# A two-layer graph network: third buffers in the histogram and the first layer, low parts on GpSimd, and the mending of rows moved into the attention layer's block

### What is the reference?

```python
src, dst: 206250 edges over 6250 nodes, sorted by dst; 2 relation types; D = 64, 4 heads of 16
# layer 0
h = relu(layernorm(x))
score = sigmoid(concat(h[src], relation_emb[edge_type]) @ att_w + att_b)
aggr = segment_sum(score * h[dst], src, 6250)
x = x + tanh(aggr @ W_w.T + W_b)
# layer 1
h = relu(layernorm(x))
keys, queries, values = per-head linear maps of h
W_k, W_v = two small networks of edge_attr (softplus(.) - log 2 between two linear layers)
qk = sum(queries[src] * (lin(W_k * keys[dst])), axis=-1)      # one number an edge and head
alpha = segment_softmax(qk, src)
aggr = segment_sum(alpha * lin(W_v * values[dst]), src, 6250)
out = x + lin(softplus(lin(h) + aggr) - log 2)
```

### What does the change do?

The histogram's loops are written out and use three buffers of one-hot matrices instead of two. In `relation_layer` the buffers become three, the DVE's order is changed so that the next chunk's base subtraction and remainder stand beside this chunk's one-hot matrix, and from chunk 16 on the low part is subtracted by GpSimd. The comparison of rows between partitions (`peer`, `no_peer`, `heir`, `is_last`) moves to the end of `relation_nodes`, and the rest of the mending from `attention_nodes` to the end of `attention_layer`; the last chunk's products are made in two parts (20 tiles, then 6), and its last scan and its packing in two halves. The code for unsorted input, which these inputs do not take, is left out here, and so is the removal of the old mending.

```diff
         tile, bank, sem = helpers(k, ctx)
         src_i, dst_i, typ_i, tmp_i = (tile(n, [P, NT], I32) for n in ("src_i", "dst_i", "typ_i", "tmp_i"))
+        k.lo_hot.append(tile("lo_hot2", [P, P, T], BF16))
...
         zeros = tile("zeros", [P, P], BF16)
-        turned = [tile(f"turned{a}", [P, COLS, P], BF16) for a in range(3)]
+        turned = [tile(f"turned{a}", [P, COLS, P], BF16) for a in range(2)]
+        turned.append(tmp_i[:, 0:COLS * P // 2].bitcast(BF16).rearrange("p (j c) -> p j c", c=P))
...
 
-        def pairs(eng, body, first, end):
-            with eng.Fori(first, end) as i:
+        def pairs(body, first, end):
+
+            for i in range(first, end):
                 body(i)
 
...
                 def body(i):
-                    for b in range(2):
-                        pe.wait_ge(s_hot, 4 * i + 2 * b + 2)
+                    for n in (2 * i, 2 * i + 1):
+                        b = n % 3
+                        pe.wait_ge(s_hot, 2 * n + 2)
                         for t in range(T):
                             last = nc.tensor.matmul(counts[:, 0:HI], k.lo_hot[b][:, :, t], k.hi_hot[b][:, :, t], start=False, stop=False)
                         last.then_inc(s_counted, 1)
 
                 pe.wait_ge(s_set, ZEROS)
...
                     hot.begin(i)
-                    for b in range(2):
-                        wait(dve, s_counted, 2 * i + b - 1)
-                        onehots(k, hot, bass.ds(i * 2 * T + b * T, T), b)
+                    for n in (2 * i, 2 * i + 1):
+                        wait(dve, s_counted, n - 2)
+                        onehots(k, hot, bass.ds(n * T, T), n % 3)
                     hot.end()
 
                 body(0)
...
     nc = k.nc
...
         tile, bank, sem = helpers(k, ctx)
...
         got = tile("got_r", [P, T, D])
-        rel = [tile(f"rel{b}", [P, T], BF16) for b in range(2)]
-        lo = [tile(f"lo_r{b}", [P, P, T], BF16) for b in range(2)]
-        high = [tile(f"high{b}", [P, T, D], BF16) for b in range(2)]
-        rest = [tile(f"rest_r{b}", [P, T, D]) for b in range(2)]
-        low = [tile(f"low{b}", [P, T, D], BF16) for b in range(2)]
+        rel = [tile(f"rel{b}", [P, T], BF16) for b in range(B)]
+        lo = [tile(f"lo_r{b}", [P, P, T], BF16) for b in range(B)]
+        high = [tile(f"high{b}", [P, T, D], BF16) for b in range(B)]
+        rest = [tile(f"rest_r{b}", [P, T, D]) for b in range(B)]
...
 
-            return second[:, m * S2:(m + 1) * S2, :].rearrange("p s (e c) -> p (s e) c", e=SUPER)
+            return second[:, m * S2:(m + 1) * S2, :].rearrange("p s (e c) -> p (s e) c", e=SUPER)[:, :, DST:REC]
+
+        def by_gpsimd(n):
+
+            return n >= FIRST_BY_GPSIMD
+
+        def lowest(eng, b, tiles):
+
+            mid = rest[b][:].rearrange("p t d -> p (t d)").bitcast(BF16).rearrange("p (t d e) -> p t d e", d=D, e=2)
+            return eng.tensor_tensor(low[b][:, 0:tiles, :], rest[b][:, 0:tiles, :], mid[:, 0:tiles, :, 1], ALU.subtract)
 
         with nc.Block() as block:
             @block.sync
             def _(sp):
                 def body(i):
-                    for b in range(2):
-                        wait(sp, s_rest, 2 * i + b - 1)
+                    for n in (2 * i, 2 * i + 1):
+                        wait(sp, s_lo, n - B + 1)
                         for e in range(SUPER):
-                            sp.dma_start(rec[b][:].rearrange("p (s e) c -> p s e c", e=SUPER)[:, :, e, DST:REC],
-                                         records_v[bass.ds(i * 2 + b, 1), :, :, e, DST:REC].rearrange("n p s c -> (n p) s c")).then_inc(s_rec[b], 16)
+                            sp.dma_start(rec[n % B][:].rearrange("p (s e) c -> p s e c", e=SUPER)[:, :, e, :],
+                                         records_v[n:n + 1, :, :, e, DST:REC].rearrange("n p s c -> (n p) s c")).then_inc(s_rec[n % B], 16)
 
                 each(body)
...
                 def way(slow):
+                    for h in range(SECOND):
+                        straddling(h)
                     if not slow:
-                        pool.sem_inc(k.s_passed, 1)
+                        for n in range(FIRST_BY_GPSIMD, CHUNKS + SECONDS):
+                            pool.wait_ge(s_lo, n + 1)
+                            lowest(nc.gpsimd, n % B, T if n < CHUNKS else tiles2).then_inc(s_split[n % B], 1)
                         return
                     each(body)
...
 
-                def add(n, b, tiles, to):
+                def add(n, tiles, to):
+                    b = n % B
                     pe.wait_ge(s_high, n + 1)
...
-                        copy(2 * i + b, b, rec[b][:], T)
+                    for n in (2 * i, 2 * i + 1):
+                        copy(n, rec[n % B][:], T)
 
                 each(body)
                 for m in range(SECONDS):
...
+                def relative(n, of, base, tiles):
+                    return v.tensor_tensor(rel[n % B][:, 0:tiles].rearrange("p (s e) -> p s e", e=SUPER), of[:, :, SRC - DST].rearrange("p (s e) -> p s e", e=SUPER),
+                                           bc(base, 2, SUPER), ALU.subtract)
+
+                def one_hots(n, tiles):
+                    return v.tensor_tensor(lo[n % B][:, :, 0:tiles], k.iota_b[:, :, 0:tiles], bc(rel[n % B][:, 0:tiles], 1, P), ALU.is_equal)
+
+                def remainder(n, of, tiles):
+                    dve.wait_ge(s_high, n + 1)
+                    v.tensor_tensor(rest[n % B][:, 0:tiles, :], of[:, :, H0 - DST:REC - DST], high[n % B][:, 0:tiles, :], ALU.subtract)
+
+                def arrived(n):
+                    if n < CHUNKS:
+                        dve.wait_ge(s_rec[n % B], 16 * SUPER * (n // B + 1))
+                    else:
+                        dve.wait_ge(s_second, 16 * SECOND)
+
...
+                def entered(n):
+                    of, base, tiles = place(n)
+                    arrived(n)
+                    wait(dve, s_lo, n - B + 1)
+                    relative(n, of, base, tiles).then_inc(s_in, 1)
+
+                def way(slow):
                     if slow:
...
-                    wait(dve, s_used, n - 1)
-                    c.mark(v.tensor_tensor(rel[b][:, 0:tiles].rearrange("p (s e) -> p s e", e=SUPER), of[:, :, SRC].rearrange("p (s e) -> p s e", e=SUPER),
-                                           bc(base, 2, SUPER), ALU.subtract))
-                    c.wait()
-                    dve.sem_inc(s_in, 1)
-                    c.mark(v.tensor_tensor(lo[b][:, :, 0:tiles], k.iota_b[:, :, 0:tiles], bc(rel[b][:, 0:tiles], 1, P), ALU.is_equal))
-                    dve.wait_ge(s_high, n + 1)
-                    v.tensor_tensor(rest[b][:, 0:tiles, :], of[:, :, H0:REC], high[b][:, 0:tiles, :], ALU.subtract).then_inc(s_rest, 1)
-                    dve.wait_ge(s_rest, n + 1)
-                    mid = rest[b][:].rearrange("p t d -> p (t d)").bitcast(BF16).rearrange("p (t d e) -> p t d e", d=D, e=2)
-                    c.wait()
-                    v.tensor_tensor(low[b][:, 0:tiles, :], rest[b][:, 0:tiles, :], mid[:, 0:tiles, :, 1], ALU.subtract).then_inc(s_split, 1)
-                def way(slow):
...
-                    def body(i):
-                        c.begin(i)
-                        for b in range(2):
-                            n = 2 * i + b
-                            split(n, b, rec[b][:], k.base1[:, bass.ds(n * TS, TS)], T, slow, lambda: dve.wait_ge(s_rec[b], 16 * SUPER * (i + 1)))
-                        c.end()
-                    each(body)
-                    c.turn, c.n = PAIRS, 0
-                    for m in range(SECONDS):
-                        split(CHUNKS + m, m % 2, second_rows(m), k.base2[:, 1 + m * S2:1 + (m + 1) * S2], tiles2, slow,
-                              lambda: dve.wait_ge(s_second, 16 * SECOND))
+                        for n in range(CHUNKS + SECONDS):
+                            unsorted(n)
+                        return
+                    entered(0)
+                    remainder(0, rec[0][:], T)
+                    for n in range(CHUNKS + SECONDS):
+                        tiles = place(n)[2]
+                        more = n + 1 < CHUNKS + SECONDS
+                        if more:
+                            entered(n + 1)
+                        dve.wait_ge(s_in, n + 1)
+                        wait(dve, s_used, n - B + 1)
+                        one_hots(n, tiles).then_inc(s_lo, 1)
+                        if not by_gpsimd(n):
+                            dve.wait_ge(s_lo, n + 1)
+                            lowest(v, n % B, tiles).then_inc(s_split[n % B], 1)
+                        if more:
+                            wait(dve, s_used, n + 1 - B + 1)
+                            remainder(n + 1, place(n + 1)[0], place(n + 1)[2])
...
+                pe.wait_ge(s_set, 3)
+                nc.tensor.matmul(p_out[0][:, 0:3 * P], k.ones[:], diag[:].rearrange("p v k -> p (v k)"), start=True, stop=True).then_inc(s_node, 1)
...
```

(197 more changed lines are left out.)

142 lines of the change are left out of this document (42 added, 100 removed).

### What did one profiled run look like?

The page is one execution under the profiler, slowest core; times in us unless marked ns, Lnnn a source line. Parts: engine busy times, 40 slices in busy tenths (PEclk is TensorE's granted clock), DMA queues, the critical chain, the costliest instruction groups (busy, mean ns, idle before and its releaser), DMA issues. The chain is left out here.

```text
span 4948.0 us, 70654 instructions
## 1 busy us (share of the span) xinstructions
PE 2697.9 (55%) x21110; PEld 1687.3 (34%) x21110; DVE 3843.8 (78%) x9123; ACT 2601.6 (53%) x5276; POOL 3258.7 (66%) x3388
## 2 busy tenths in 40 slices
PE   7777766676667666762988433333333333333333
PEld 7644444444444444442888211111111111111113
DVE  8999988898888888883998367666676666766664
ACT  4166666566656665661222455555555555555552
POOL 0057777777777777777300677777777777777774
PEclk9555555555555555555776655555555555555556
DMA  5222222222222222224875544444444444444431
GB/s 59 65 80 88 88 87 81 85 88 87 84 81 88 87 84 81 88 72 98 175 154 103 111 119 118 127 127 128 117 119 128 128 128 119 121 123 127 128 94 36
DMA packets 691470, 507.85 MB, mean 103 GB/s; under 512 B 588445, under 2 KB 605213, under 8 KB 691108
## 3 DMA queue, kind: packets, MB, share of 16 engines
q1 hardware_dynamic: 573012, 246.99, 20.9%
q0 software_dynamic: 108736, 196.93, 13.2%
q10 hardware_dynamic: 9360, 59.56, 3.0%
HBM read 289.96 MB, written 213.26 MB: 102 GB/s over the span
## 5 line engine op out<-in xcount | busy, mean ns | idle before, releaser
L625 POOL DMA_INDIRECT records<-rec,place x1612 | 1550.9, 962 | 747.9 <-issue 465.9
L1409 POOL DMA_INDIRECT got_a<-kv_table,idx_a x1612 | 1525.0, 946 | 496.2 <-issue 489.2
L861 DVE SCALAR_TENSOR_TENSOR same_before<-p_src,src_f,before 128x128 bf16<-128x128 f32 x1612 | 775.0, 536 | 0.0
L1575 DVE TENSOR_TENSOR prod<-got_a,wide 128x1664 f32<-128x1664 f32 x62 | 117.1, 1888 | 586.3 <-DMA got_a<-kv_table,idx_a 586.3
L668 PE MATMUL p_src<-fields,select 3*128 3x512 bf16 x434 | 248.3, 572 | 561.9 <-DVE same_before L861 561.4
L1430 PE MATMUL p_z<-attr_t,w_t 128*128 128x512 f32 x248 | 219.0, 987 | 603.6 <-ACT soft L1474 603.6
L1434 PE MATMUL p_a<-relu,w_t 128*128 128x512 f32 x248 | 228.9, 1027 | 503.4 <-DVE relu L1559 315.6
L643 PE MATMUL p_look<-table_low,lo_hot_t 128*128 128x98 bf16 x1612 | 410.2, 281 | 0.0
L643 PE MATMUL p_look<-table_rest,lo_hot_t 128*128 128x98 bf16 x1612 | 409.7, 280 | 0.0
L643 PE MATMUL p_look<-table,lo_hot_t 128*128 128x98 bf16 x1612 | 402.3, 278 | 0.0
L731 ACT ACTIVATE h_gated<-p_h,gate_s 128x64 f32<-128x64 f32 x1586 | 372.3, 315 | 40.7 <-ACT gate_s L725 1.7
(11 more groups left out here) (372 smaller groups left out, 8183.4 us busy)
## 6 DMA issues: line engine op xcount, KB each, us to landing
sums<-packed_a ACTq DMA_DIRECT2D x62, 936.0 KB, 3.8
q_starts<-zero_q SPq DMA_DIRECT2D x62, 884.0 KB
rec_r<-records SPq DMA_DIRECT2D x124, 442.0 KB, 5.2
qin<-q_starts SPq DMA_DIRECT2D x62, 884.0 KB, 6.8
attr_a<-records SPq DMA_DIRECT2D x62, 442.0 KB, 4.9
records<-rec,place POOLq DMA_INDIRECT x1612
got_a<-kv_table,idx_a POOLq DMA_INDIRECT x1612
stage<-in_edge_attr SPq DMA_DIRECT2D x61, 416.0 KB, 3.8
```

What stands on the lines that cost most here:

```text
L625: nc.gpsimd.indirect_dma_start(k.records, bass.IndirectOffsetOnAxis(ap=place[b][:, t:t + 1], axis=0), rec[b][:, t, :], None).then_inc(s_se ...
L861: last = v.scalar_tensor_tensor(same_before[:, first:first + j + 1, :].rearrange("p g e -> p (g e)"), p_src[:, 0:(j + 1) * P], k.src_f[:, ...
L1409: nc.gpsimd.indirect_dma_start(got[b][:, t, :], None, k.kv_table, bass.IndirectOffsetOnAxis(ap=idx[b][:, t:t + 1], axis=0)).then_inc(s_got ...
```

### How long did it take before?

| | us |
|---|---|
| median of 3 runs | 4949.2 |
| the profiled execution, its own time | 4949.68 |
| its span in the profile | 4948.0 |
| DVE busy | 3843.8 (78%) |
| GpSimd (POOL) busy | 3258.7 (66%) |
| TensorE (PE) busy | 2697.9 (55%) |
| ScalarE (ACT) busy | 2601.6 (53%) |

### Did it help?

New time over old: 1.0037, so close to no change.

The changed kernel takes 4966.9 us (median of 7 runs, 4965.7 to 4968.2) against 4948.95 us in the runs beside it: ratio 1.0037, interval 1.0026 to 1.0048. It is slower by 18 us, where 58 us less were forecast. The span of its profiled execution is 4965.1 us.

What follows compares the result with a forecast made beforehand. With low parts on GpSimd from chunk 16, TensorE was to bound the first layer at 5.4 us a chunk. Savings of 35 + 2 + 9 + 12 = 58 us gave about 4891 us, range 4872 to 4960.

Steps and rivals of the forecast that it cites:

- The step that failed: First layer, from chunk 16: low parts go to GpSimd, TensorE becomes the limit, 50 x 0.7 = 35 us less.
- The rival: First layer: GpSimd and DVE hold each other up, 7.6 us a chunk, kernel 4999 us; chance one in four.
- the other gains: Outside GpSimd's share: new order 2 us, histogram 9 us, end of the attention layer 12 us less.
- the new order: First layer, first 16 chunks: DVE's changed order of operations gains some 2 us.
- The histogram's third buffer: Histogram: a third buffer hides most of DVE's 10.4 us of waits for TensorE, about 9 us less.
- The end of the attention layer: Earlier products 5 us, half the packing 1.8 us, mending under the store 6 to 7 us: sum 13 us less.
- three passes and the weighing: End of attention layer: the last chunk's 20-tile products run before its last gather lands, 5 us gained.
- From store to scatter: End of attention layer: most mending moves under the last store, 6 to 7 us less of 17 us.
- The row comparison: Peer rows made earlier, in the node stage: costs about 1 us, taken off the 13 us.

### Why was the prediction wrong?

The main cause of the outcome is the subtraction of the low parts given to GpSimd from chunk 16 on: it costs about 60 us, and the rest of the change saves 41 (1 - 0.9917 of 4949). With all low parts left to DVE and everything else of the change kept, the kernel took 4906.3 us (0.9917 of the kernel before), with the share on GpSimd 4966.9 us (1.0037). The 60 us are two losses.

- **The step that failed: 50 chunks move DVE's 1.89 us to GpSimd, TensorE becomes the limit, 35 us less.** Its condition, that GpSimd "disturbs nobody", did not hold. GpSimd's subtraction and a DVE operation with two operands in SBUF exclude each other: the chunk is the sum 1.80 (DVE's remainder `rest_r`) + 2.87 (until GpSimd is done, spent in the tiny base subtraction `rel`) + 1.80 (the one-hot matrix `lo_r`) = 6.47 us, against 5.64 us with the low part on DVE. That is 0.83 us in each of 50 chunks, and with the share taken away the layer was 42 us shorter (its last matmul came 60.5 us sooner, 18.6 us of it from the sort). When the second operand of `rel` was put in PSUM, `rel` took 0.19 us and `lo_r` behind it 4.53 us: the wait moved to the next operation with two SBUF operands, so it is not DVE as such that is held. The Trainium skill, page "SBUF — State Buffer", section "Who interferes with whom", has this as a rule: such a DVE instruction and a GpSimd instruction that reads SBUF contend for a shared read interface, and whoever starts first keeps it for its whole instruction. The traces agree, in both directions: with half of the tiles, GpSimd's operation lasted 3.16 us when it started behind `rest_r` and 1.57 us when it was first, and then `rest_r` lasted 2.74 us instead of 1.89. So of the 4.55 us with all tiles 1.65 were spent behind `rest_r`.
- **The rival was named, with too high a price.** The prediction gave "DVE's 4.0 us plus GpSimd's whole operation", 7.6 us a chunk, one chance in four. The form was right; GpSimd's time was 2.9 us, not 3.6, and DVE's own share 3.6 us, not 4.0, as its operations of 1.88 us start 1.80 us apart. (With the other gains the rival's terms add up to 5001 us, not to the 4999 us given.) In the last piece of the layer, with DVE idle, 1536 elements a partition took GpSimd 2.75 us, 1.8 ns each. By the Trainium skill, "GPSIMD Engine Reference", section "3.1 Elementwise — side-by-side cycle accounting" (4497 ns for an fp32 add of 2048 elements), it would be an estimated 3.4 us; the operands here are fp32 and bf16, and the measurement decides.
- **The base of that step was wrong as well.** The 35 us were 6.1 us minus TensorE's 5.4 us. TensorE's price was low: where it set the pace a chunk took 5.6 us. And the new order and the third buffer alone took the chunk to 5.64 us, which the prediction valued at 2 us, for 16 chunks alone; by the start of the first and last matmul they shortened the layer from 393.8 to 369.2 us, 25 us. Behind that TensorE stands close: with GpSimd's work halved or replaced by a fill, so that DVE waited for TensorE, the layer was only 2 us shorter. So on top of the new order an undisturbed GpSimd could have brought about 2 us, not 35.
- **A term that was missing: the sort, 18 us.** Its scatters went from 958 to 967 ns at the median and from 962 to 974 ns in the mean (1550.9 to 1570.0 us in all), 1612 times, one after the other, on the engine that sets the sort's pace (2068 us from first to last, at 1.28 us each). All kernels with a GpSimd subtraction somewhere show 967 or 968 ns, even with a single one after the sort (4927.0 us against 4906.3 us); all without show 958 or 959 ns, also with 50 more waits in GpSimd's stream. The added tiles were ruled out: alone in the kernel before they left it at 1.0002. Why the instruction's presence does this stays open.
- **The histogram's third buffer, 9 us forecast, 11.5 us measured.** DVE's wait fell from 10.4 to 1.6 us, 8.8 of the 11.5; the rest no run takes apart. But what the histogram gained, the slower scatters took back.
- **The end of the attention layer, 13 us forecast, 9.6 us measured.** From the last gather to the last store 5.0 us were gained for 6.8. The forecast counted three passes and the weighing of the first 20 tiles. They waited 4.0 us for the networks' output from TensorE and ended about 0.4 us after the last gather had landed. And the weighing was no gain: in the kernel before it ran beside work of ScalarE's that DVE then still had to wait 0.46 us for; now DVE waits 1.79 us at that place. From store to scatter 8.1 us were gained for 6 to 7. The step missed was the change of block, which used to lie under the store and the mending and now stands behind the scatter: 6.45 us to the next gather for 3.0 us. The row comparison, moved into the stage of the nodes, cost 0.2 us there (91.6 to 91.8 us from the layer's last matmul to the first gather behind), about 1 us forecast.

So the terms that have nothing to do with GpSimd's share came out at 41 us less where 23 less were forecast, and GpSimd's share, 60 us more where 35 less were forecast, decided the sign.

### What carries over to other kernels?

Work moved from VectorE to GpSimd must be priced as a sum, not as a maximum, where, as here, GpSimd reads SBUF and VectorE's instructions beside it read two SBUF operands; look for a tiny operation with an impossible duration, since the wait is booked as busy time. Before an engine is relieved, find what stands next behind it: here TensorE stood less than 0.1 us a chunk behind, and a better order had already brought nearly all there was. And compare durations of untouched instructions too: 12 ns in the mean, 1612 times in a row, was a third of the loss.

### What did the runs show of the hardware?

- With one elementwise `TENSOR_TENSOR` (fp32 minus bf16) in GpSimd's program each indirect scatter from SBUF was longer, from the start of the program, by 9 ns at the median (958 to 967 ns) and 12 ns in the mean, those of the node stage too (958 to 969 ns at the median); the indirect gathers of the attention layer stay at 944 ns.
- GpSimd's subtraction of fp32 and bf16 to bf16 took 1.57 us for 832 and 2.75 us for 1536 elements a partition with DVE idle, about 1.8 to 1.9 ns an element; DVE takes 1.89 us for 1664.
- With one operand in PSUM a DVE `TENSOR_TENSOR` ran in its usual 0.19 us beside GpSimd's; with both in SBUF it waited 2.75 us. Whichever of the two engines started first was not held: DVE's operation of 1.89 us then made half a subtraction on GpSimd last 3.16 us instead of 1.57.
